# Weight and first-expert loads issued from ScalarE's queue at the head of a layer in place of SyncE's

## The chip, the cores and the metric

One Trainium2 chip, 8 NeuronCores, each running the same program on one batch element; nothing is exchanged between cores. The metric is the device time of the slowest core, in microseconds (us). Each core has TensorE (PE; its weight loads are PEld), VectorE (DVE), ScalarE (ACT), GpSimd (POOL) and SyncE (SP). Queue names such as SPq are the sequencers that issue DMAs.

## The reference, cut to what matters

For each batch element of 512 tokens by 256 features, three attention layers of 16 heads by 16 features and two mixtures of experts, all in float32:

```
x = x + tanh(g0) * cross_attention(layernorm(x), ctx, mask)        # layer 0
x = x + tanh(g1) * ffn(layernorm(x))                               # layer 1 + "swiglu"
      h = x + attention(rmsnorm(x)); h + moe_8_experts_top2(rmsnorm(h))
x = x + tanh(g2) * cross_attention(layernorm(x), ctx)              # layer 2
x = x + tanh(g3) * lora_experts_top2(layernorm(x))                 # "lora"
```

Each attention is softmax(q k^T / 4) v per head, then an output projection.

## The kernel before, in words

A float32 product is made from high and low parts, each a float32r array: the high part is a rounded copy, the low part the rest. So each layer's three weight matrices K, Q, V (256 KB each) are loaded into `w_raw`, split by POOL into `w_part` (`split_weights`, L543 and L545), and used. `w_raw` has one buffer; layer n+1 may be loaded into it when POOL has split layer n's (the semaphore `w_low` has reached 3(n+1)).

Attention of a layer goes in this order. PE makes K and Q (`task`, L631), ACT takes the high part (`take`, L918 and L932) and DVE the low part into `qk_part`. Then SP copies them within SBUF into `q_stack` and `k_stack` (`load_stack`, L380): 16 heads in four groups g of four, per group three copies of Q and three of K of 128 KB each, 24 in a layer, of which POOL issues two in layers 0 and 1 (L502). Each copy writes 16 partitions. With them go constant rows (`load_fill` L386, `set_ones` L393).

The loop over `STEPS` then runs two passes over the 64 units (16 heads by 4 tiles of 128 queries). Unit i of the first pass is a score matmul (L726) and a DVE maximum over it (L1190). After 16 units a group's maxima are split, transposed by PE (L653, task N, for group 0 at step 18), taken to `max_rows` by ACT (L942), whose tile the trace calls gates_t, and copied by SP into two rows of `q_stack` (`load_max`, L402, 16 KB). The second pass starts 24 steps (`LAG`) behind: at step 24 PE waits for `max_loaded[0]`, then makes the transposed scores with the maximum already taken off (L742), which ACT turns into exponentials (L992) and PE weighs V with (L796). `keep_clock` matmuls (L758) fill early steps. PE takes its instructions in order, so while it waits at step 24, steps 25 and later of the first pass wait too.

SP's program is one list, in order: first the inputs and layer 0's weights; then per layer the fills and stack copies, `load_max(layer, 0)`, the loads in question, and `load_max` of groups 1 to 3; in layer 1 experts 1 to 7 follow. Expert 0 (1,536 KB) goes to `raw0`, a buffer nobody used before, and is first read at the end of layer 1 (`high_weights(-1)`).

ACT's `attention(layer)` starts with the takes of the `before` list (layer 0: C, T, K, Q, V; layer 1: T, Q, K) and then enters the loop.

Of the kernel before, what the change touches and what calls it, by code (L numbers as in the profile page):

```python
# [46 lines left out]
LAYERS = 3  # L47
# [29 lines left out]
KINDS_W = ("K", "Q", "V")  # L77
# [97 lines left out]
def build(nc, ins, out_d):  # L175
# [53 lines left out]
    w_raw = sb("w_raw", [P, 3, NC, D])  # L229
# [27 lines left out]
    raw = [raw0[:, :], probs_flat[:, 0:RAW], probs_flat[:, RAW:2 * RAW]]  # L257
# [34 lines left out]
    w_loaded = {k: sem(f"w_loaded_{k}") for k in KINDS_W}  # L292
    raw_loaded = [sem(f"raw_loaded{i}") for i in range(3)]
# [66 lines left out]
    @block.sync  # L360
    def _(sp):
        def load_w(layer, kind):
            m = KINDS_W.index(kind)
            after(sp, w_low, 3 * layer)
            sp.dma_start(w_raw[:, m], ins["att_w"][layer, m]).then_inc(w_loaded[kind], 16)

        def load_stack(layer, op, g):

            dst, order = ((q_stack, Q_ORDER), (k_stack, K_ORDER))[op]
            c, rows = g // (CH // GH), slice(GROUP * (g % (CH // GH)), GROUP * (g % (CH // GH)) + GROUP)  # L370
            task = (layer, "QK"[op], c)
            masked = op == 1 and layer == 0
            for part in range(2):
                if part == 0:
                    sp.wait_ge(*((k0_high, c + 1) if masked else (x_act, x_act_of(task))))
                else:
                    sp.wait_ge(*((k0_low, c + 1) if masked else (x_dve, x_dve_of(task))))
                for r in range(len(order)):
                    if order[r] == part and (layer, op, g, r) not in STACKED_BY_POOL:
                        sp.dma_start(dst[HD * r:HD * r + HD, GH * g:GH * g + GH, :].bitcast(F32),  # L380
                                     qk_part[rows, op, part, c, :].bitcast(F32)).then_inc(stack_loaded[g], 16)

        def load_fill(c, which):
            after(sp, exped, which * UNITS)
            rows = slice(FILL_ROW, FILL_ROW + 2)
            sp.dma_start(k_stack[rows, CH * c:CH * c + CH, :].bitcast(F32),  # L386
                         fill_rows[FILL_AT:FILL_AT + 2, which:which + 1, :].bitcast(F32).broadcast_to([2, CH, S])
                         ).then_inc(fill_loaded[c], 16)

        def set_ones(stack, row, heads, signal):  # L390

            count = heads.stop - heads.start
            sp.dma_start(stack[row:row + 2, heads, :].bitcast(F32),  # L393
                         fill_rows[FILL_AT:FILL_AT + 2, 2:3, :].bitcast(F32).broadcast_to([2, count, S])).then_inc(signal, 16)

        def load_max(layer, g):

            if g < NG - 1:
                sp.wait_ge(x_act, x_act_of((layer, "N", g)))
            else:  # L400
                sp.wait_ge(x_dve, x_dve_of((layer, "N", g)))
            sp.dma_start(q_stack[MAX_ROW:MAX_ROW + 2, GH * g:GH * g + GH, :].bitcast(F32),  # L402
                         max_rows.bitcast(F32)).then_inc(max_loaded[g], 16)

        def load_expert(e):
            if e >= 3:
                sp.wait_ge(e_low_pool, e_pool_count(e - 3, BLOCKS - 1))
                sp.wait_ge(e_low_dve, e_dve_count(e - 3, BLOCKS - 1))
            elif e >= 1:
                sp.wait_ge(pv_done, 2 * NG * NT)  # L410
            sp.dma_start(raw[e % 3], ins["exp_w"][e]).then_inc(raw_loaded[e % 3], 16)

        sp.dma_start(mask_b[:, :], ins["mask"]).then_inc(mask_loaded, 16)
        sp.dma_start(consts[:, 0:CONST_FIRST], ins["consts"][:, 0:CONST_FIRST]).then_inc(const_loaded, 16)
        sp.dma_start(x_res[:, :, :], tiles_of(ins["x"])).then_inc(x_loaded, 16)
        sp.dma_start(c_in[:, :, :], tiles_of(ins["ctx"])).then_inc(ctx_loaded, 16)
        for kind in KINDS_W:
            load_w(0, kind)
        sp.dma_start(consts[:, CONST_FIRST:], ins["consts"][:, CONST_FIRST:]).then_inc(rest_loaded, 16)
        for n in range(LAYERS):  # L420
            sp.dma_start(wo[:, n], ins["att_w"][n, 3]).then_inc(wo_loaded, 16)

        for layer in range(LAYERS):
            if layer == 0:

                sp.wait_ge(fill_made, 5)
                sp.wait_ge(k_set, 1)
                load_fill(0, 0)
                sp.wait_ge(q_set, 1)
                set_ones(q_stack, FILL_ROW, slice(0, CH), ones_set[0])  # L430
                for g in range(2):
                    load_stack(0, 1, g)
                    load_stack(0, 0, g)
                sp.wait_ge(k_set, 2)
                load_fill(1, 0)
                sp.wait_ge(q_set, 2)
                set_ones(q_stack, FILL_ROW, slice(CH, H), ones_set[1])
                for g in range(2, NG):
                    load_stack(0, 1, g)
                    load_stack(0, 0, g)  # L440
            elif layer == 1:
                for c in range(NC):
                    load_fill(c, 1)
                for g in range(NG):
                    load_stack(1, 0, g)
                    load_stack(1, 1, g)
            else:
                sp.wait_ge(y_made, E0 * NT)
                set_ones(k_stack, MAX_ROW, slice(0, H), k_ones_set)
                for g in range(2):  # L450
                    load_stack(2, 1, g)
                sp.wait_ge(q_set, 3)
                for g in range(NG):
                    if g >= 2:
                        load_stack(2, 1, g)
                    load_stack(2, 0, g)
            load_max(layer, 0)
            if layer + 1 < LAYERS:
                for kind in KINDS_W:
                    load_w(layer + 1, kind)  # L460
            if layer == 0:
                load_expert(0)
            for g in range(1, NG):
                load_max(layer, g)
            if layer == 1:
                for e in range(1, E0):
                    load_expert(e)
                sp.wait_ge(e_low_pool, e_pool_count(6, BLOCKS - 1))
                sp.wait_ge(e_low_dve, e_dve_count(6, BLOCKS - 1))
                sp.dma_start(raw0[:, 0:NC * FF], ins["lora_w"][0]).then_inc(lora_loaded, 16)  # L470
                sp.dma_start(raw0[:, NC * FF:2 * NC * FF], ins["lora_w"][1]).then_inc(lora_loaded, 16)
        stores = ((0, 2), (2, 3), (3, 4))
        for start, stop in stores:
            sp.wait_ge(out_made, stop)
            sp.dma_start(tiles_of(out_d)[:, start:stop, :], y_out[:, start:stop, :]).then_inc(out_stored, 16)
        sp.wait_ge(out_stored, 16 * len(stores))
# [434 lines left out]
    def _(act):  # L911
# [59 lines left out]
        def attention(layer):  # L971
# [9 lines left out]
            for kind, i, _ in before[layer]:  # L981
                if kind != "C":
                    take(layer, kind, i)
            for i in range(STEPS):
                e = i - LAG
                if 0 <= e < UNITS:
                    n = UNITS * layer + e
                    at = n // GH
                    act.wait_ge(kq_scored, n + 1)
                    if e % GH == 0:  # L990
                        after(act, pv_done, at - 2)
                    act.activation(probs[:, at % 3, e % GH, :], ps[:, E_BANK[e], :], ACT.Exp, scale=SCALE).then_inc(exped, 1)  # L992
                if i in O_COPY_AT and O_COPY_AT.index(i) != DVE_GROUP:
                    g = O_COPY_AT.index(i)
                    act.wait_ge(pv_done, NT * (NG * layer + g + 1))
                    if layer or g:
                        act.wait_ge(x_made, x_index[((NG * layer + g - 1) // NG, "O", (g - 1) % NG)] + 1)
                    act.activation(o_raw[:, :], ps[:, PV_BANKS[g], :], ACT.Copy).then_inc(pv_taken, 1)
                if (layer, i) == (1, O_AT[NG - 1]):
                    act.wait_ge(exped, 2 * UNITS)  # L1000
                    for _ in high_weights(-1):
                        pass
                for kind, k, _ in during[layer].get(i, ()):
                    take(layer, kind, k)
# [386 lines left out]
```

## Time and profile before

| | us |
|---|---|
| median of 3 runs | 480.31 (480.26 to 481.23) |
| profiled execution, span of the slowest core (core 0) | 466.6 |
| spans of the 8 cores in it | 463.9 to 466.6 |
| PE busy | 421.8 (90%) |
| DVE busy | 301.6 (65%) |
| ACT busy | 195.4 (42%) |
| POOL busy | 136.9 (29%) |

The span runs from the first to the last instruction of the program on a core; a run's time also takes in what lies ahead of and behind it, 13.7 us between the median of the runs and this span (the page gives no time of its own for the profiled execution). Layer 0 lies at about 20 to 114 us of the span, layer 1 at 118 to 206, the eight experts at 206 to 354, layer 2 at 354 to 439, the low-rank experts to the end.

### The profile page before, as it was taken

How to read it: one execution, taken by the hardware profiler on the slowest of the kernel's cores; microseconds unless marked ns; L12 is line 12 of the kernel's file. 1: busy time of each engine (PE TensorE's matmuls, PEld its weight loads, DVE VectorE, ACT ScalarE, POOL GpSimd, SP SyncE). 2: the span in 40 equal slices, each digit the busy share in tenths (PEclk: the TensorE clock that was granted, in tenths of full speed). 3: DMA queues.
4: the chain of work that ended last, by engine and by line, in shares of the span. 5: the costliest groups of instructions: out<-in, count | busy, mean ns of one | idle time of the engine just before them, and what ended most of it. 6: DMA issues, size and time to landing. Idle time of an engine off the chain costs nothing.

```text
span 466.6 us, 6155 instructions; the slowest of 8 cores (463.9 to 466.6 us)
## 1 busy us (share of the span) xinstructions
PE 421.8 (90%) x2274; PEld 305.2 (65%) x2274; DVE 301.6 (65%) x577; ACT 195.4 (42%) x358; POOL 136.9 (29%) x103
## 2 busy tenths in 40 slices
PE   5488599999866999999899999999989699999996
PEld 5375465546655645477688888888879375553766
DVE  6936778723557787145867777777767499871445
ACT  1330067774300776845533234223212117678242
POOL 6653540000500400043445456455246500000002
PEclk9687979999979899999899999999999769999998
DMA  7249920000399100061023123210201990000001
GB/s 192 98 71 121 175 117 0 2 3 7 53 121 132 38 1 2 3 194 78 17 119 135 42 94 136 94 44 1 90 1 49 121 109 1 3 0 4 0 2 45
DMA packets 11140, 29.34 MB, mean 63 GB/s; under 512 B 1670, under 2 KB 3462, under 8 KB 10086
## 3 DMA queue, kind: packets, MB, share of 16 engines
q1 hardware_dynamic: 10918, 28.42, 29.0%
q0 software_dynamic: 192, 0.52, 0.8%
q8 instruction: 18, 0.29, 0.3%
q14 instruction: 12, 0.10, 0.1%
HBM read 18.52 MB, written 0.52 MB: 41 GB/s over the span
## 4 chain that ended last, share of the span: by engine, by line
PE 77%; DVE 9%; DMA 8%; issue 2%; ACT 2%; SPq 0%; POOL 0%; DVEq 0%
PE ps L815 17%; PE ps L726 12%; PE ps L742 11%; PE ps L832 10%; PE ps L796 10%; PE ps L758 4%; DMA q_stack<-gates_t 4%; DMA q_stack<-qk_part 3%; DVE neg_max L1190 2%; PE ps L631 2%; DMA k_stack<-qk_part 1%; PE ps L618 1%; PE ps L660 1%; PE ps L780 1%; PE ps L868 1%
## 5 line engine op out<-in xcount | busy, mean ns | idle before, releaser
L1190 DVE TENSOR_REDUCE neg_max<-ps 128x1 f32<-128x512 f32 x192 | 120.1, 682 | 39.0 <-PE ps L726 38.5
L992 ACT ACTIVATE probs<-ps 128x512 f32<-128x512 f32 x192 | 101.4, 599 | 49.4 <-PE ps L742 48.5
L726 PE MATMUL ps<-k_stack,q_stack 126*128 126x512 f32 x192 | 91.4, 504 | 13.8 <-DMA q_stack<-qk_part 7.7
L742 PE MATMUL ps<-q_stack,k_stack 128*128 128x512 f32 x192 | 75.9, 431 | 9.0 <-DMA q_stack<-gates_t 9.0
L726 PEld LDWEIGHTS ps<-k_stack,q_stack 126*128 126x128 f32 x192 | 41.3, 217 | 49.8 <-DVE neg_max L1190 26.0
L742 PEld LDWEIGHTS ps<-q_stack,k_stack 128*128 128x128 f32 x192 | 36.6, 197 | 31.7 <-ACT probs L992 15.8
L1019 ACT ACTIVATE o_t<-ps 128x512 f32<-128x512 f32 x32 | 19.1, 597 | 84.0 <-PE ps L815 84.0
L796 PE MATMUL ps<-probs,v_aug 128*32 128x512 f32 x384 | 51.1, 605 | 0.6 <-ACT probs L992 0.6
L815 PE MATMUL ps<-x_part,k_stack 128*128 128x512 f32 x192 | 47.2, 395 | 0.0
L815 PE MATMUL ps<-x_part,q_stack 128*128 128x512 f32 x192 | 46.6, 392 | 0.0
L758 PE MATMUL ps<-consts 128*128 128x128 f32 x254 | 39.6, 297 | 5.0 <-DMA consts<-in_consts 5.0
L758 PEld LDWEIGHTS ps<-consts 128*128 128x128 f32 x254 | 39.0, 213 | 6.9 <-DMA consts<-in_consts 5.0
L815 PEld LDWEIGHTS ps<-x_part,k_stack 128*128 128x128 f32 x192 | 35.7, 192 | 6.8
L815 PEld LDWEIGHTS ps<-x_part,q_stack 128*128 128x128 f32 x192 | 35.1, 188 | 7.2 <-ACT x_part L928 0.2
L832 PE MATMUL ps<-q_stack 128*128 128x256 f32 x128 | 26.5, 290 | 2.3 <-DVE q_stack L1261 2.3
L593 POOL TENSOR_TENSOR k_stack<-probs,q_stack 128x512 fp32r<-128x512 f32 x2 | 3.0, 1516 | 84.3 <-ACT q_stack L1036 84.3
L832 PE MATMUL ps<-k_stack,qk_part 128*128 128x256 f32 x192 | 25.2, 283 | 1.3 <-POOL qk_part L574 1.3
L832 PEld LDWEIGHTS ps<-k_stack,qk_part 128*128 128x128 f32 x192 | 24.7, 191 | 2.4 <-POOL qk_part L574 1.5
L832 PEld LDWEIGHTS ps<-q_stack 128*128 128x128 f32 x128 | 21.7, 197 | 3.3 <-issue 2.7
L563 POOL TENSOR_TENSOR q_stack<-raw,q_stack 128x512 fp32r<-128x512 f32 x6 | 8.4, 1430 | 42.8 <-ACT q_stack L968 42.8
L552 POOL TENSOR_SCALAR h_res<-x_res,mean_var,small 128x256 f32<-128x256 f32 x4 | 4.8, 1214 | 53.7 <-DVE x_norm L1078 53.6
L1275 DVE TENSOR_TENSOR o_raw<-o_t,ps 128x512 f32<-128x512 f32 x16 | 11.0, 687 | 14.8 <-PE ps L815 14.8
(170 smaller groups left out, 586.1 us busy)
## 6 DMA issues: line engine op xcount, KB each, us to landing
probs<-in_exp_w SPq DMA_DIRECT2D x5, 1536.0 KB, 7.5
raw<-in_exp_w SPq DMA_DIRECT2D x3, 1536.0 KB, 8.2
k_stack<-qk_part SPq DMA_DIRECT2D x34, 128.0 KB, 7.9
q_stack<-qk_part SPq DMA_DIRECT2D x34, 128.0 KB, 8.6
w_raw<-in_att_w SPq DMA_DIRECT2D x9, 256.0 KB, 7.5
raw<-in_lora_w SPq DMA_DIRECT2D x2, 512.0 KB, 3.9
wo<-in_att_w SPq DMA_DIRECT2D x3, 256.0 KB, 8.0
x_res<-in_x SPq DMA_DIRECT2D x1, 512.0 KB, 7.0
```

The costliest lines, as they stand in the source:

```text
L563: pool.tensor_tensor(e_part[n % 2][1][:, block_cols(i)], raw[n % 3][:, block_cols(i)], e_part[n % 2][0][:, block_cols(i)].bitcast(F32), AL ...
L631: last = pe.matmul(out, w_part[wp][:, m, c, tile(i)], data[ap][:, c, :], start=n == 0, stop=n == 5)
L726: pe.matmul(ps[:, M_BANKS[i % len(M_BANKS)], :], q_stack[0:MAX_ROW, h, t * P:t * P + P], k_stack[0:MAX_ROW, h, :], start=True, stop=True). ...
L742: pe.matmul(ps[:, E_BANK[e], :], k_stack[:, GH * g + j, kt * P:kt * P + P], q_stack[:, GH * g + j, :], start=True, stop=True).then_inc(kq_ ...
L758: pe.matmul(ps[:, PV_BANKS[0], 0:P], ident, ident, start=True, stop=True)
L796: last = pe.matmul(ps[VW * j:VW * j + VW, PV_BANKS[g], :], v_aug[:, kt, GH * g + j, :], probs[:, at % 3, j, :], start=kt == 0, stop=kt == ...
L815: last = pe.matmul(dst[:, f % 2, :], part(e, wp, which)[:, c * FF + f * P:c * FF + f * P + P], x_part[ap][:, c, :], start=k == 0, stop=k == 5)
L832: last = pe.matmul(ps_y[:, t % 2, 0:D], hid_part[e % 2][ap][:, f, t * P:t * P + P], part(e, wp, 2)[:, f * D:f * D + D], start=k == 0, stop ...
L992: act.activation(probs[:, at % 3, e % GH, :], ps[:, E_BANK[e], :], ACT.Exp, scale=SCALE).then_inc(exped, 1)
L1019: act.activation(silu[:, f % 2, :], ps_g[:, f % 2, :], ACT.Silu).then_inc(silu_made, 1)
L1190: dve.tensor_reduce(neg_max[:, n // 16 % 2, t, j:j + 1], ps[:, M_BANKS[i % len(M_BANKS)], :], AX.X, ALU.max, negate=True).then_inc(maxed, 1)
L1275: dve.tensor_tensor(hid[f % 2][:, :], silu[:, f % 2, :], ps_u[:, f % 2, :], ALU.mult)
```

## The change

The three weight loads of the next layer, and in layer 0 the load of expert 0, are taken out of SP's list, where they stood behind `load_max(layer, 0)`, and are issued by ACT between the last take of the `before` list and the first step of the loop. The wait on `w_low` goes with them. Sizes, sources, targets and semaphores are the same.

```diff
@@ sync, in the loop over layers
             load_max(layer, 0)
-            if layer + 1 < LAYERS:
-                for kind in KINDS_W:
-                    load_w(layer + 1, kind)
-            if layer == 0:
-                load_expert(0)
             for g in range(1, NG):
                 load_max(layer, g)
@@ scalar, attention(layer)
             for kind, i, _ in before[layer]:
                 if kind != "C":
                     take(layer, kind, i)
+            if layer + 1 < LAYERS:
+                for m, kind in enumerate(KINDS_W):
+                    act.wait_ge(w_low, 3 * (layer + 1))
+                    act.dma_start(w_raw[:, m], ins["att_w"][layer + 1, m]).then_inc(w_loaded[kind], 16)
+            if layer == 0:
+                act.dma_start(raw[0], ins["exp_w"][0]).then_inc(raw_loaded[0], 16)
             for i in range(STEPS):
```

## Rows read from the trace of the kernel before

**Rows 1.** The page: its head, and the share of DMA busy in 40 slices.

```profile
span 466.6 us, 6155 instructions; the slowest of 8 cores (463.9 to 466.6 us)
...
DMA  7249920000399100061023123210201990000001
```

**Rows 2.** The chain that ended last: start us, us, what (layers 0, 1, 2).

```profile
30.11 6.76 DMA q_stack<-qk_part
...
51.24 7.47 DMA q_stack<-gates_t
...
125.00 6.81 DMA k_stack<-qk_part
...
144.98 6.54 DMA q_stack<-gates_t
...
382.86 2.41 DMA q_stack<-gates_t
```

**Rows 3.** PE's waits, 36 to 60 us: us in total, times, longest.

```profile
PE ps L742 <- DMA q_stack<-gates_t: 4.8, 1, 4.8
```

**Rows 4.** PE's waits, 120 to 155 us.

```profile
PE ps L726 <- DMA k_stack<-qk_part: 5.6, 1, 5.6
PE ps L742 <- DMA q_stack<-gates_t: 3.9, 1, 3.9
```

**Rows 5.** Timeline of SP's queue, 0 to 60 us: start us, us to issue.

```profile
33.86 1.87 SPq L380 DMA_DIRECT2D q_stack<-qk_part  x3
...
43.44 1.88 SPq L380 DMA_DIRECT2D q_stack<-qk_part  x3
...
51.95 1.44 SPq L365 DMA_DIRECT2D w_raw<-in_att_w  x3
53.43 0.43 SPq L411 DMA_DIRECT2D raw<-in_exp_w  x1
```

**Rows 6.** Timeline of SP's queue, 122 to 148 us.

```profile
136.03 1.88 SPq L380 DMA_DIRECT2D k_stack<-qk_part  x3
...
145.68 1.45 SPq L365 DMA_DIRECT2D w_raw<-in_att_w  x3
```

**Rows 7.** Windows: length, engines' busy us, granted PE clock, DMA share, GB/s.

```profile
36.00:56.00 20.00, 16.32 (x59) 11.29 (x59) 16.19 (x27) 1.35 (x3) 9.84 (x11) 0.83 1.09 125
57.00:62.00 5.00, 3.25 (x8) 2.58 (x9) 1.66 (x3) 1.79 (x3) 2.58 (x4) 0.50 0.92 362
136.00:150.00 14.00, 11.48 (x62) 8.84 (x60) 12.85 (x23) 1.74 (x4) 0.00 (x0) 1.00 1.10 122
151.00:154.00 3.00, 2.43 (x7) 1.94 (x8) 1.49 (x3) 1.67 (x3) 0.66 (x2) 0.74 0.59 208
```

**Rows 8.** DMA queues, 126 to 128 us: packets, MB, share (q0 POOL's).

```profile
q0 software_dynamic: 39, 0.13, 58.2%
q1 hardware_dynamic: 64, 0.10, 45.5%
```

**Rows 9.** DMA queues, 130 to 132 us.

```profile
q1 hardware_dynamic: 157, 0.26, 111.6%
```

**Rows 10.** DMA issues, 35 to 35.5 us: KB each, median us to landing.

```profile
q_stack<-qk_part SPq DMA_DIRECT2D x2, 128.0 KB, 8.3
```

**Rows 11.** DMA issues, 52 to 54 us.

```profile
raw<-in_exp_w SPq DMA_DIRECT2D x1, 1536.0 KB, 10.7
w_raw<-in_att_w SPq DMA_DIRECT2D x3, 256.0 KB, 7.4
```

**Rows 12.** Timeline of ACT, 20 to 66 us: start, us, [idle before].

```profile
33.64 0.60 ACT L937 ACTIVATE v_aug<-ps 128x512 f32<-128x512 f32 x1 [0.84 <-PE ps L641]
42.82 0.38 ACT L944 ACTIVATE gated_bias<-ps 128x256 f32<-128x256 f32 x1 [8.59 <-PE ps L649]
```

**Rows 13.** Timeline of ACT, 108 to 160 us.

```profile
126.30 0.60 ACT L932 ACTIVATE qk_part<-ps 128x512 fp32r<-128x512 f32 x1 [0.76 <-PE ps L631]
134.83 0.39 ACT L937 ACTIVATE v_aug<-ps 128x256 f32<-128x256 f32 x1 [7.93 <-PE ps L641]
```

**Rows 14.** Timeline of POOL, 28 to 75 us.

```profile
50.67 2.37 POOL L535 TENSOR_TENSOR x_res<-x_res,gated_bias 128x1024 f32<-128x1024 f32 x1
59.25 0.61 POOL L543 CAST w_part<-w_raw 128x512 fp32r<-128x512 f32 x1 [6.22 <-DMA w_raw<-in_att_w]
```

**Rows 15.** Timeline of PE, 20 to 66 us: steps 16 and 24 of layer 0.

```profile
47.67 0.47 PE L726 MATMUL ps<-k_stack,q_stack 126*128 126x512 f32 x1
...
53.49 0.49 PE L726 MATMUL ps<-k_stack,q_stack 126*128 126x512 f32 x1
```

## The prediction

> **What bounds the kernel now.** I read the chain of waits first, then the engine that waits, then the DMA engines in those stretches. The page puts the span at 466.6 us and shows the DMA engines idle in most slices but full at the head of each layer [rows 1]. The chain there is not arithmetic: at the head of layer 0 it runs through a stack copy (6.76 us) and then through the 16 KB copy of group 0's maxima (7.47 us from issue to landing); in layer 1 through the same pair (6.81 and 6.54 us); in layer 2 the maxima's copy takes only 2.41 us [rows 2]. PE stands idle for it 4.8 us in layer 0 and 3.9 us in layer 1, and another 5.6 us at layer 1's first stack copy [rows 3, 4]. These waits are on the path: the kernel waits for DMA at exactly the places that the edit touches.
>
> The question is why 16 KB take 7 us. What stands right behind that copy in SP's queue are the moved loads [rows 5, 6], so they look guilty. But look at what stands ahead. The last stack copies of layer 0 are issued by 45.3 us, and the windows show the 16 engines full (share 1.09) from 36 to 56 us, before a byte of the loads can have gone, since they are issued from 51.95 [rows 5, 7]. In that stretch they move only 125 GB/s; when the stack copies are out, the loads go at 362 GB/s [rows 7]. Layer 1 shows the same: share 1.10 at 122 GB/s from 136 to 150 us, loads issued from 145.68 [rows 6, 7]. So the maxima's copy waits for a backlog of stack copies ahead of it in its own queue, and the loads behind it mostly fill engines that are coming free.
>
> **The change, part by part.**
>
> Removed from SP: seven issues, 1.44 + 0.43 us in layer 0 and 1.45 us in layer 1 [rows 5, 6]. Behind them on SP stand only the maxima's copies of groups 1 to 3, which are produced a whole group later. Gain 0; if something did stand there, at most 3.3 us.
>
> Added to ACT: seven issues of about the same length, some 2 us in layer 0 and 1.5 us in layer 1. In layer 0 ACT ends its last take at 34.24 and has nothing until 42.82 (idle 8.59); in layer 1 it ends at 126.90 and has nothing until 134.83 (idle 7.93) [rows 12, 13]. Cost 0, hidden in these idles; without them it would be those 2 and 1.5 us. The waits on w_low that come along are already met: layer 0's V, which ACT has just taken, needed the same splits, and layer 1's were made around 59 to 65 us, beginning with the split at 59.25 [rows 14]. Nothing queues behind them.
>
> POOL's split of the next layer's weights, which now waits 6.22 us for the load [rows 14], comes earlier by some 6 us in layer 0. Nobody awaits it before the next layer: 0.
>
> The transfers themselves. This is where the time is. They begin at about 34 us rather than 52, and at 127 rather than 146. At both moments the engines already have more stack copies than they can move, and the path waits for the end of that backlog. The loads now go on ACT's queue beside SP's. What they take from the engines, the stack copies and the maxima's copy behind them get later. Price of it, from both sides:
> - Upper end, full price: every byte is served at the loads' own rate and the backlog stands still meanwhile. Layer 0: 3 x 256 + 1,536 KB = 2.36 MB at 362 GB/s [rows 7, 11] = 6.5 us. Layer 1: 0.79 MB = 2.2 us. Sum 8.7 us.
> - Lower end, 0: the stack copies leave the engines at a third of the rate that the loads reach, so they are held by something that the loads (all 128 partitions, where a stack copy writes 16) need not share. A gain is not excluded either; it is a rival below.
> - The nearest row where two queues meet is the head of layer 1: from 126 to 128 us POOL's two copies move 39 packets beside SP's 64; alone, from 130 to 132, SP's queue moves 157 [rows 8, 9]. The second queue is no filler of gaps: SP's falls to 41%. These copies write as few partitions as SP's, so the loads should be somewhat cheaper per packet. I take two thirds of full price: 4.3 us in layer 0, 1.5 us in layer 1.
>
> Is this delay on the path? Layer 0: step 24 is reached at 53.98 and waits until 58.7 [rows 2, 3, 15], so whatever delays the landing adds to it one for one. Group 1's stack, issued by 35.73 [rows 5], lands some 8.3 us after issue [rows 10], about 43.7, and step 16 needs it at 47.67 [rows 15]: 4.0 us of room, just used up by the 4.3, but a wait there is swallowed by the longer one at step 24, and the two don't add. Layer 1: PE already waits both for group 0's stack and for the maxima [rows 4]; both get later by the same backlog, and again they don't add.
>
> The clock: in layer 1 PE's wait is short enough that part of the first 3 us after it still runs at the full 2.4 GHz (granted mean 0.74 in 151 to 154 us; in layer 0, after the longer wait, 0.50, the 1.2 GHz level) [rows 7]. With a longer wait that part is lost: at most 0.24 x 3 = 0.7 us; I take 0.2.
>
> Sum: 4.3 + 1.5 + 0.2 = 6.0 us. The profiled span goes from 466.6 to 472.6; the median of the runs lies 13.7 us above the span, in a part that the edit does not touch: 480.3 + 6.0 = 486.3 us.
>
> On the rate I weigh one rule. The trace shows the stack copies, SBUF to SBUF, at 125 GB/s with all engines full [rows 7]. The Trainium skill (DMA: Bandwidth & Descriptors, section "Where 436 GB/s comes from") puts the ceiling for SBUF to SBUF at the fabric's 435 GB/s; by that, 24 copies of 128 KB would be through in an estimated 7 us, no backlog would be left at 51 us, and the loads behind the maxima's copy would be left as its only brake, which is the faster rival below. The trace does not agree in this kernel.
>
> **The rivals.**
>
> *Faster: the loads behind are the brake.* If engines that work on several transfers at once let 2.25 MB issued right behind slow the 16 KB copy, then taking them away gives layers 0 and 1 the 2.41 us of layer 2: 7.47 - 2.41 + 6.54 - 2.41 = 9.2 us on paper, of which PE can take back no more than its idle, 4.8 + 3.9 = 8.7 us [rows 2 to 4]: 471.6 us. It decides if the stack copies have landed by about 52 us. For it: layer 2, the only layer without loads, is the only one with a short landing. Against it: the engines are full at the low rate until 56 us and 150 us [rows 7], and in the new place the loads lie ahead. Chance 0.09.
>
> *No change: the loads ride in the slack.* If what holds the stack copies to a third of the rate is their narrow target, engines could serve loads between without delay; 480.3 us. Against it: SP's fall to 41% beside POOL [rows 8, 9]. The rule of the Trainium skill that DMAs of all issuing engines end on the same 16 engines and that spreading them saves only the sequencer's time (DMA: Bandwidth & Descriptors, "Issuing engines are not separate DMA queues") would also give about this, as the only saving is issue time that nobody awaits. Chance 0.11.
>
> *Slower by more: full price or above.* The expert's long rows hold an engine longer per turn than a stack row, so the stack copies may lose more than the average, and the maxima's copy with them: 8.7 us and the 0.7 of the clock, 489.7 us. For it: at the head of layer 1 POOL's 0.13 MB cost SP's queue 93 of 157 packets, 1.2 us [rows 8, 9], more than 362 GB/s would make it. Chance 0.18.
>
> **How the numbers follow.** The forecast, a slowdown between a fifth and all of full price (482 to 489), has 0.62. A difference under 0.2%, about 1 us, can hardly be told from no change here. Slower by over 0.2%: 0.62 + 0.18 = 0.80; within: 0.11; faster: 0.09. The range leaves out the faster and the no-change case, 0.20 together, and holds the rest: 481.5 to 490.
>
> **What would show it.** Right: in layers 0 and 1 the maxima's copy lands later than 58.7 and 151.5 us, PE's idle for it grows to about 9 and 5 us, the windows from 36 us on show more than 125 GB/s, and the quick tail at 362 GB/s is gone. POOL's split starts at about 53 us. Layer 2 and the experts keep their lengths. Wrong: a landing of 2 to 3 us for the maxima in layers 0 and 1 (the faster rival), or landings that do not move while the loads show in the early windows (the slack).

## The result, and the profile after

The changed kernel takes 486.18 us (median, 485.97 to 487.2) where the kernel before takes 480.26 in the same measurement: a ratio of 1.0139, 95% interval 1.012 to 1.0159, or 5.9 us slower. Forecast were 486.3 us.

In several executions of either kernel some cores run at a lower granted clock than others and set the time (484.3 us of the 486.18 are the span of the slowest core, at 0.892), so core 0 is read below, which has 0.942 in the trace of after and 0.941 in that of before.

The cores of the profiled execution of after: span and granted clock.

```profile
core 0: 472.7 us, clock 0.942
...
core 6: 485.4 us, clock 0.887
```

Core 0's span grew from 466.6 to 472.7 us, by 6.1 us. Its chain of waits, core 0 after: start us, us, what.

```profile
30.00 6.69 DMA q_stack<-qk_part
...
51.06 13.08 DMA q_stack<-gates_t
...
131.00 6.74 DMA k_stack<-qk_part
...
152.16 6.87 DMA q_stack<-gates_t
...
387.60 3.61 DMA q_stack<-gates_t
```

Beside [rows 2]: the maxima's copy of layer 0 is issued at the same time (51.06 against 51.24) and lands at 64.14 in place of 58.71, 5.4 us later. Layer 1's first stack copy starts 6.0 us later than before, and its maxima land at 159.03 in place of 151.52, 7.5 us later. In layer 2 the copy is issued 4.7 us later than before and lands 5.9 us later, so its longer 3.61 us add nothing to the 6.0 us by which that layer is late. In layer 0 the maxima land right behind the last stack copy. That copy is issued at about 44.7 us before and lands 13.4 us later, at about 58.1; DMA issues of before, 44.9 to 45 us:

```profile
q_stack<-qk_part SPq DMA_DIRECT2D x1, 128.0 KB, 13.4
```

After, it is issued at about 44.1 us and lands 19.8 us later, at about 63.9; core 0, 44.5 to 44.6 us:

```profile
q_stack<-qk_part SPq DMA_DIRECT2D x1, 128.0 KB, 19.8
```

PE's waits, core 0 after, 36 to 68 us:

```profile
PE ps L737 <- DMA q_stack<-gates_t: 10.4, 1, 10.4
```

and 110 to 165 us:

```profile
PE ps L721 <- DMA k_stack<-qk_part: 5.5, 1, 5.5
PE ps L737 <- DMA q_stack<-gates_t: 4.2, 1, 4.2
PE ps L648 <- DVE max_parts L1200: 1.0, 1, 1.0
```

Against [rows 3, 4], the wait in layer 0 has grown from 4.8 to 10.4 us, that in layer 1 from 3.9 to 4.2, and a wait of 1.0 us for DVE is new. Where the DMA time went shows in the windows, core 0 after (columns as in [rows 7]):

```profile
38.00:44.00 6.00, 5.73 (x13) 3.50 (x12) 4.77 (x9) 0.38 (x1) 0.73 (x1) 0.58 1.07 193
44.00:50.00 6.00, 5.52 (x27) 4.24 (x28) 5.93 (x11) 0.38 (x1) 5.13 (x5) 1.00 1.06 288
51.00:60.00 9.00, 2.82 (x14) 2.06 (x13) 4.06 (x7) 0.04 (x1) 7.35 (x7) 0.82 1.08 125
61.00:64.00 3.00, 0.00 (x0) 0.00 (x0) 0.00 (x0) 0.00 (x0) 0.00 (x0) 0.50 0.14 30
```

The engines are as full as before, but from 38 to 50 us they move 193 and 288 GB/s instead of 125: the loads go through there. At 51 us, when the maxima are ready, they fall back to the 125 GB/s of stack copies that were put off, and the quick tail at 362 GB/s [rows 7] is gone. Split by queue, core 0 after, 44 to 50 us (q10 is ACT's, q1 SP's):

```profile
q10 hardware_dynamic: 141, 1.52, 92.0%
q1 hardware_dynamic: 134, 0.21, 13.9%
```

SP's queue moves 0.21 MB in these 6 us; alone it moved 0.26 MB in 2 us [rows 9]. In packets the two queues are nearly even, 141 to 134, but one of q10's carries some 11 KB and one of q1's 1.6 KB (MB by packets), and q10's take 92.0% of the engines' time. Group 2's first stack copy is the one that stands behind the loads. Issued at about 37 us, it landed 8.0 us after issue before; DMA issues of before, 37.1 to 37.6 us:

```profile
k_stack<-qk_part SPq DMA_DIRECT2D x1, 128.0 KB, 8.0
```

and 15.1 us after issue in core 0 after, 37.0 to 37.6 us:

```profile
k_stack<-qk_part SPq DMA_DIRECT2D x1, 128.0 KB, 15.1
```

What was put at nothing: ACT's timeline, core 0 after, shows the seven issues in its idle, and its next work on time.

```profile
33.54 1.52 ACTq L982 DMA_DIRECT2D w_raw<-in_att_w  x3
35.09 0.64 ACTq L984 DMA_DIRECT2D raw<-in_exp_w  x1
42.66 0.38 ACT L939 ACTIVATE gated_bias<-ps 128x256 f32<-128x256 f32 x1 [8.53 <-PE ps L644]
...
132.31 2.38 ACTq L982 DMA_DIRECT2D w_raw<-in_att_w  x3
140.75 0.38 ACT L932 ACTIVATE v_aug<-ps 128x256 f32<-128x256 f32 x1 [7.85 <-PE ps L636]
```

The issues start while ACT's last take is still running, and PE's product, not ACT, ends the idle behind them.

### The profile page after: what moved, and what is told of

The parts are those of the page before. It is cut to its first block, busy times and chain, and to the rows that moved or that the text cites. A ratio compares the mean times of both kernels' runs of the same rounds, so it can differ in the third digit from the quotient of the medians.

```text
span 485.4 us, 6155 instructions; the slowest of 8 cores (470.3 to 485.4 us)
## 1 busy us (share of the span) xinstructions
PE 435.7 (90%) x2274; PEld 314.8 (65%) x2274; DVE 302.6 (62%) x577; ACT 197.6 (41%) x358; POOL 137.2 (28%) x103
## 4 chain that ended last, share of the span: by engine, by line
PE 77%; DMA 9%; DVE 9%; issue 2%; ACT 2%; SPq 0%; POOL 0%; DVEq 0%
PE ps L810 17%; PE ps L721 11%; PE ps L737 11%; PE ps L791 10%; PE ps L827 9%; DMA q_stack<-gates_t 5%; PE ps L753 4%; DMA q_stack<-qk_part 2%; DVE neg_max L1191 2%; PE ps L626 2%; DMA k_stack<-qk_part 1%; PE ps L648 1%; PE ps L775 1%; PE ps L655 1%; PE ps L613 1%
## 5 line engine op out<-in xcount | busy, mean ns | idle before, releaser
L993 ACT ACTIVATE probs<-ps 128x512 f32<-128x512 f32 x192 | 103.3, 600 | 62.6 <-PE ps L737 61.5
L721 PE MATMUL ps<-k_stack,q_stack 126*128 126x512 f32 x192 | 94.9, 524 | 12.5 <-DMA q_stack<-qk_part 7.3
L737 PE MATMUL ps<-q_stack,k_stack 128*128 128x512 f32 x192 | 79.5, 450 | 14.9 <-DMA q_stack<-gates_t 14.9
L721 PEld LDWEIGHTS ps<-k_stack,q_stack 126*128 126x128 f32 x192 | 43.6, 231 | 49.8 <-DVE neg_max L1191 27.5
L737 PEld LDWEIGHTS ps<-q_stack,k_stack 128*128 128x128 f32 x192 | 39.4, 212 | 38.9 <-ACT probs L993 17.0
L791 PE MATMUL ps<-probs,v_aug 128*32 128x512 f32 x384 | 55.2, 650 | 0.4 <-ACT probs L993 0.4
L753 PE MATMUL ps<-consts 128*128 128x128 f32 x254 | 40.7, 303 | 4.9 <-DMA consts<-in_consts 4.9
L753 PEld LDWEIGHTS ps<-consts 128*128 128x128 f32 x254 | 40.3, 219 | 6.7 <-DMA consts<-in_consts 4.9
```

The source lines that it names most:

```text
L721: pe.matmul(ps[:, M_BANKS[i % len(M_BANKS)], :], q_stack[0:MAX_ROW, h, t * P:t * P + P], k_stack[0:MAX_ROW, h, :], start=True, stop=True). ...
L737: pe.matmul(ps[:, E_BANK[e], :], k_stack[:, GH * g + j, kt * P:kt * P + P], q_stack[:, GH * g + j, :], start=True, stop=True).then_inc(kq_ ...
L753: pe.matmul(ps[:, PV_BANKS[0], 0:P], ident, ident, start=True, stop=True)
L791: last = pe.matmul(ps[VW * j:VW * j + VW, PV_BANKS[g], :], v_aug[:, kt, GH * g + j, :], probs[:, at % 3, j, :], start=kt == 0, stop=kt == ...
```

## The experiments

Two chips were used. On the first (the first four runs) the kernel before takes 479.83 us, on the second 468.3 to 468.4. The expectations name times against some 480 us, so on the second chip their differences are what counts. The first four have no interval; their differences are between medians of 4 to 7 executions. Landings are from issue to landing of group 0's maxima, on cores at a granted clock over 0.93.

**1. The weights alone, and 2. expert 0 alone, on ACT's queue.**

```diff
 # against the changed kernel. 1: act, as in the change, without expert 0; sync:
             load_max(layer, 0)
+            if layer == 0:
+                load_expert(0)
 # 2: act, as in the change, without the weights; sync:
             load_max(layer, 0)
+            if layer + 1 < LAYERS:
+                for kind in KINDS_W:
+                    load_w(layer + 1, kind)
```

Expected of 1: 

> Only the three weight loads of a layer are issued by ACT; expert 0 stays on SP behind the maxima's copy. Turn-taking theory (the loads take DMA turns from the backlog of stack copies, and the maxima's copy of group 0 waits at the end of that backlog): layer 0's share of the loss falls with the bytes from 5.5 to about 2 us, layer 1 keeps its 1.5 us, so about 483.8 us; the maxima's copy lands some 9.5 us after issue in layer 0. Rival (any second queue costs about the same, whatever it carries): about 486.

Expected of 2: 

> Only expert 0 is issued by ACT in layer 0; the weights stay on SP. Turn-taking theory: about 3.5 to 4.3 us in layer 0 and nothing in layer 1, so about 484 us; the maxima's copy lands about 11 us after issue in layer 0 and as before (6.5 us) in layer 1; the losses of this run and of the one with the weights alone add up to that of the whole change. Rival (the 12 KB rows hold the engines beyond their bytes): over 5 us, and the two runs don't add up.

Measured: 484.26 us (about 4.4 over before) and 482.99 (about 3.2 over). The chain of 1, core 2:

```profile
50.99 9.93 DMA q_stack<-gates_t
...
148.80 6.93 DMA q_stack<-gates_t
```

and of 2, core 2:

```profile
50.65 11.41 DMA q_stack<-gates_t
...
148.08 6.54 DMA q_stack<-gates_t
```

Layer 0's landing, 7.79 us on this core before, grows by 2.1 us for 0.79 MB and by 3.6 us for 1.57 MB; on core 3, 7.93 before, by 2.7 and 3.1 (10.66 and 11.03 us). With all 2.36 MB it grew by 5.6 us on core 0. So a second queue does not cost the same whatever it carries, and long rows are not dearer for their bytes: 2.0 to 2.3 us per MB for the expert and 2.7 to 3.5 for the weights, as against the 2.8 that 362 GB/s would make. The delay is not in proportion to the bytes, and a fixed part in it is not excluded. The times add up to 7.6 us, more than the 5.9 of the whole; that excess is not explained.

**3. The loads later.** They stay on SP, behind the maxima of group 1.

```diff
             load_max(layer, 0)
-            ... the loads ...
+            load_max(layer, 1)
+            ... the loads ...
-            for g in range(1, NG):
+            for g in range(2, NG):
                 load_max(layer, g)
```

Expected: 

> The loads stay on SP but stand behind the maxima's copy of group 1 in place of group 0, so that nothing is queued behind the first copy while it is under way. Backlog theory: the first copy still lands 6 to 7.5 us after issue in layers 0 and 1, and the time stays within 1 us of 480.3. Rival (the loads right behind are the brake): it lands after about 2.4 us, and the time falls to about 472.

Measured: 478.72 us, about 1.1 under before. The chain, core 0:

```profile
49.91 6.54 DMA q_stack<-gates_t
...
142.91 6.21 DMA q_stack<-gates_t
```

With nothing queued behind it the copy still takes 6.2 to 6.5 us. The loads right behind it cost about 1 us in both layers together; number 11 tests whether the other 4 us over layer 2's 2.41 [rows 2] are what stands ahead.

**4. The same moment, on SP's own queue.**

```diff
                 for g in range(2):
                     load_stack(0, 1, g)
                     load_stack(0, 0, g)
+                for kind in KINDS_W:
+                    load_w(1, kind)
+                load_expert(0)
                 sp.wait_ge(k_set, 2)
...
                     load_stack(1, 1, g)
+                    if g == 0:
+                        for kind in KINDS_W:
+                            load_w(2, kind)
... (the loads behind load_max(layer, 0) are gone)
```

Expected: 

> The loads are issued at about the moment of the change, but on SP's own queue: in layer 0 between the stack copies of groups 1 and 2, in layer 1 behind those of group 0. Bytes-ahead theory: full price, since the queue is served in order: 5.5 to 6.5 us in layer 0 and about 2 us in layer 1, so 487 to 488.5 us, with group 0's stack of layer 1 and group 1's of layer 0 on time. Rival (it is the second queue, taking turns, that does the harm): near 480 to 482.

Measured: 484.33 us, about 4.5 over before; the maxima of layer 0 land 11.6 and 13.0 us after issue, on cores 2 and 3:

```profile
50.33 11.62 DMA q_stack<-gates_t
```

```profile
48.84 12.97 DMA q_stack<-gates_t
```

The two stacks are on time: on core 2 PE waits 5.5 us for layer 1's first one, as before, and for none at step 16 of layer 0. The rival (the harm is in the second queue) falls for the 4.5 us; the remaining 1.4 of the change's 5.9 could be the queue's. The size was set too high: most of the loss of the change, not more than it.

**5. and 6. The maxima from ACT's queue**, in the kernel before and in the changed one. ACT's queue has nothing else in it in 5.

```diff
 # act, take(); load_max(layer, 0) leaves SP
             last.then_inc(x_act, 1)
+            if (kind, i) == ("N", 0):
+                act.wait_ge(x_act, x_act_of((stage, kind, i)))
+                act.dma_start(q_stack[MAX_ROW:MAX_ROW + 2, 0:GH, :].bitcast(F32), max_rows.bitcast(F32)).then_inc(max_loaded[0], 16)
```

Expected of 5: 

> The kernel before, with one edit: the 16 KB copy of group 0's maxima is issued by ACT, right behind its take, on a queue that is empty; the loads stay on SP. If the copy waits for the backlog of its own queue, it now takes turns and lands 2.5 to 4 us after issue; PE's idle for it falls from 4.8 and 3.9 us to under 1.5 us each in layers 0 and 1, and the time to 472 to 475 us. If it waits for the engines as such, it lands after 6 us or more and the time stays at 480. If the stacks of groups 1 and 2 are the next to be late, part of the gain shows up as a wait for them.

Expected of 6: 

> The changed kernel, with the same edit. The loads are ahead of the copy in ACT's queue but mostly gone by the time of its issue (expert 0 landed at 53.5 us in the changed kernel). If the whole loss of the change ran through the wait of the maxima's copy behind the delayed stack copies, the loss vanishes: 473 to 477 us, within 3 us of the kernel before with the same edit. If the loss has another way (late stacks, the clock), it stays 4 us or more above that kernel.

Measured: ratio to before 1.0088 (1.0074 to 1.0102) and 1.0139 (1.0123 to 1.0155). Number 5 is slower, not faster, though the queue it uses is empty. Its chain, core 0:

```profile
51.44 8.76 DMA q_stack<-gates_t
...
146.69 7.96 DMA q_stack<-gates_t
```

and its DMA queues, 52 to 58 us, where only SP's q1 moves anything:

```profile
q1 hardware_dynamic: 642, 1.25, 108.3%
```

and 58 to 60 us:

```profile
q10 hardware_dynamic: 10, 0.02, 2.3%
```

The copy is issued at 51.44 and not one of its packets moves before 58. With `load_max` gone from SP's list, the loads go out right behind the stack copies, at 45.5 us, so this run also put 2.36 MB in front of the copy. My theory that the backlog is that of the copy's own queue fell here. The order of issue is not kept strictly either: the maxima land at 60.20, expert 0, issued 4.2 us before them at 47.23, at about 64.1; DMA issues, 40 to 51 us:

```profile
raw<-in_exp_w SPq DMA_DIRECT2D x1, 1536.0 KB, 16.9
```

In 6 the landing is 12.2 us on core 0 and the loss against before stays: nothing is gained by the queue. It is 2.4 us above number 5, under the 3 us that were expected if the loss vanished, but only because number 5 had itself lost.

**7. to 10. POOL's queue, and the two confounded things apart.** Number 7 is the kernel before with the maxima copied by POOL, 8 is number 3 with the maxima by ACT, 9 is number 3 with the maxima by POOL, 10 the changed kernel with the maxima by POOL.

```diff
 # pool; load_max(layer, 0) leaves SP (7, 9, 10); so in layers 1 and 2
+        def first_maxima(layer):
+            pool.wait_ge(x_act, x_act_of((layer, "N", 0)))
+            pool.dma_start(q_stack[MAX_ROW:MAX_ROW + 2, 0:GH, :].bitcast(F32), max_rows.bitcast(F32)).then_inc(max_loaded[0], 16)
+        first_maxima(0)
         bias_residual(0, 0)
         split_weights(1)
```

Expected of 7: 

> The kernel before, with group 0's maxima copied from POOL's queue in place of SP's; the loads stay on SP and go out right behind the stack copies. The run with ACT's queue showed the copy's first byte 7 us after issue although nothing of ACT's was ahead, so my first theory (an own queue gets turns at once) fell. New theory: SP's and ACT's DMAs are served in the order of issue across both queues, and only POOL's queue gets turns beside them: the copy lands 3 to 4.5 us after issue, PE's wait for it falls by 3 us or more in layers 0 and 1, and the time is 4 to 8 us under the kernel before. Rival (busy engines serve every queue in the order of issue): it lands after 7 to 9 us and the time is as with ACT's queue, 3 to 4 us above the kernel before.

Expected of 8: 

> The loads stand on SP behind group 1's maxima, and group 0's maxima are copied from ACT's queue: ahead of the copy are stack copies alone, all of SP's queue. Order-of-issue theory: the queue makes no difference, it lands about 6 us after issue as in the run with the loads later, and the time is that run's, some 1 us under the kernel before. Rival (the loads ahead of it, and not the stack copies, held ACT's copy): it lands after 2.5 to 4 us, and the time falls by 5 us or more.

Expected of 9: 

> The loads stand on SP behind group 1's maxima, and group 0's maxima are copied from POOL's queue: the version that should beat both kernels. If POOL's queue gets turns: landing 3 to 4 us after issue, the time 5 to 8 us under the kernel before. If not: some 1 us under it, as with the loads later alone.

Expected of 10: 

> The changed kernel with group 0's maxima copied from POOL's queue. If the loss of the change is the longer backlog ahead of the maxima's copy, a copy that passes the backlog gives it back: within 2 us of the kernel before with the same edit. If the loss has another way too (late stacks at steps 16 and 32), that shows as a new wait of PE at a score matmul, and it stays 3 us or more above.

Measured, as ratios to before: 7 1.0109 (1.009 to 1.0128), 8 0.9987 (0.9971 to 1.0002), 9 1.0031 (1.001 to 1.0051), 10 1.0153 (1.0127 to 1.018). The chain of 7, core 0:

```profile
49.59 8.79 DMA q_stack<-gates_t
...
144.84 8.34 DMA q_stack<-gates_t
```

and of 8, core 0:

```profile
51.48 6.25 DMA q_stack<-gates_t
...
143.99 5.49 DMA q_stack<-gates_t
```

Number 8 settles what 5 left mixed: with stack copies alone ahead, ACT's copy takes 6.25 us, SP's took 6.54 in number 3. The queue makes no difference that can be seen; the stack copies issued earlier, on another queue, do. POOL's queue does not pass the backlog either (8.79 us in 7, 6.76 in 9): that theory fell too, and no queue tried passes it. 10 agrees (11.90 us); its time is 2.1 us above number 7's, between the two bounds that were expected. Number 9 also missed its other expectation: it is 0.3% slower than before, not some 1 us faster; why was not found.

**11. and 12. A shorter line ahead of the maxima.** Number 11 is number 3 with group 3's six stack copies behind the maxima, in layers 0 and 1; 12 is the changed kernel with that edit.

```diff
-                for g in range(2, NG):
+                for g in range(2, NG - 1):     # layer 1: range(NG - 1)
...
             load_max(layer, 0)
+            if layer < 2:
+                load_stack(layer, 1 - layer, NG - 1)
+                load_stack(layer, layer, NG - 1)
```

Expected of 11: 

> The kernel with the loads behind group 1's maxima, and in layers 0 and 1 group 3's six stack copies issued behind group 0's maxima in place of ahead of them (they are first needed at step 48). Backlog theory, now without regard to the queue: six copies at about 1.05 us each leave the way of the maxima's copy, which lands 2.5 to 3.5 us after issue in both layers; PE's idle for it falls from 4.8 and 3.9 us to under 1 us each; with the clock, 6 to 9 us under the kernel before. Rival (what is issued behind a copy slows it as well, since the engines are shared): it lands after 5 us or more, and the gain stays under 3 us.

Expected of 12: 

> The changed kernel with the same edit of group 3's stack copies. Backlog theory: the loads of the change and the stack copies stand in one line ahead of the maxima's copy, so taking six copies out brings its landing in layer 0 from 13.1 to about 7 us after issue and in layer 1 from 6.9 to about 2.5 us: 0 to 3 us under the kernel before, and 5 to 7 us above the run with the same edit and the loads later. Rival (the loads hold the maxima by something else than their place in the line): it stays over 4 us above the kernel before.

Measured: number 11 takes 458.01 us against 468.29, a ratio of 0.9767 (0.9747 to 0.9788); it beats both kernels. PE's waits in it, core 0, 36 to 68 us, which is all there is (the first is group 0's stack copy, for which PE waited 3.3 us before as well, though [rows 3] does not show it):

```profile
PE ps L730 <- DMA q_stack<-qk_part: 3.4, 1, 3.4
PE ps L657 <- DVE max_parts L1203: 0.5, 1, 0.5
PE ps L730 <- DVE neg_max L1194: 0.2, 1, 0.2
```

The wait for the maxima is gone, in layer 1 too (they land 2.41 and 2.49 us after issue). SP's timeline shows that group 3's copies now follow the maxima, core 0, 36 to 66 us:

```profile
50.34 0.66 SPq L402 DMA_DIRECT2D q_stack<-gates_t  x1
51.05 1.83 SPq L380 DMA_DIRECT2D k_stack<-qk_part  x3
52.93 1.88 SPq L380 DMA_DIRECT2D q_stack<-qk_part  x3
```

and are no wait of PE's. PE no longer idles there, and its granted clock stays at the 2.4 GHz level (windows of 11, core 0), where before, after the idle, it was 0.50 of that from 57 to 62 us [rows 7]:

```profile
54.00:60.00 6.00, 6.00 (x26) 2.79 (x26) 5.82 (x12) 4.86 (x9) 0.00 (x0) 1.00 0.68 77
```

So the span falls by more than the waits: on core 0 from 466.6 to 454.9, 11.7 us, of which the two idles are 8.7. In the median it is 10.3 us, where 6 to 9 were expected.

Number 12 comes out at 0.9991 (0.9981 to 1.0001): the same edit on the changed kernel gives back the change's loss and no more, and leaves it 10.3 us above number 11, where 5 to 7 were expected. Layer 1 did as expected (2.49 us). Layer 0 missed: 10.56 us in place of about 7. The stack copies of group 2, still ahead of the maxima, had themselves been put off; the last of them, DMA issues of 12, core 0, 39.3 to 39.4 us:

```profile
q_stack<-qk_part SPq DMA_DIRECT2D x1, 128.0 KB, 20.1
```

It is issued at about 39.1 us and lands at about 59.2, so taking out the copies behind it could not bring the maxima to 57; they land 1 us behind it, at 60.3. Group 3's copies, issued behind the maxima from 50.43 us on, move in the same stretch: the first lands 6.8 us after issue, at 57.2, ahead of the maxima. So here the rival of 11, that what is issued behind slows as well, is not excluded; how much of the 10.56 us it makes no run separates.

## Why the prediction was right, and where not

*The bound.* That PE waits at step 24 for a copy behind a backlog of stack copies, and not for the loads behind it, was right: number 3 takes the loads away from behind it and gains 1.1 us, number 11 takes stack copies away from ahead of it and gains 2.3%. But the text says "a backlog of stack copies ahead of it in its own queue", and that the maxima's copy is caught in SP's line. That part was wrong: numbers 5, 7 and 8 give it another queue, and it lands no earlier. Why an empty queue is held by the others' backlog stays open. The window from 36 to 56 us, cited as before any byte of the loads, reaches 4 us past their issue at 51.95; the reading holds without them, as from 50 to 52 us the share was 1.08 at 119 GB/s.

*The faster rival* had its 1 us in number 3, of the 8.7 on paper. *No change* fell with the 5.4 us of layer 0. The Trainium skill's rule on issuing engines (DMA: Bandwidth & Descriptors, "Issuing engines are not separate DMA queues") is that their DMAs all run on the same 16 engines and only issue time is saved. The trace agrees: with two queues moving the engines are as full as with one (share 1.06 against 1.09). The move was not free all the same, since the moment of issue moved with it. The same page of the Trainium skill, in "Queues, rings and completion order", has each DMA engine go round the queues that have work, a packet at a time. The changed kernel agrees from 44 to 50 us (141 packets of q10 to 134 of q1). Number 5 does not show it: no packet of the copy on ACT's queue moves for 6.5 us after its issue, while SP's q1 moves 642 from 52 to 58 us.

*The sum* was right as a total (6.0 us forecast, 6.1 on core 0) and off in its terms, which happened to cancel:

- Layer 0's transfers: 4.3 forecast, 5.4 measured (58.71 to 64.14), five sixths of full price and not two thirds. The rate that I doubted, 362 GB/s for all 2.36 MB, was nearly right. "Somewhat cheaper per packet" missed for the expert: from 44 to 50 us its 141 packets take 92.0% of the engines' time and SP's 134 take 13.9% (shown above). Group 1's stack lands 11.2 us after issue in place of 8.3, at about 46 us, still ahead of step 16, where PE has no new wait.
- By the start of layer 1 the chain is another 0.6 us late (131.00 against 125.00). Most of it comes in the first 7 us behind the wait, where PE's granted clock is 0.50 from 64 to 70 us and was 0.60 from 58.7 to 65 us before; the sum had a term of the clock for layer 1 alone. No run separates this.
- Layer 1: 1.5 forecast, 1.5 measured (7.5 less the 6.0 that it starts late).
- Given back, and not foreseen: 1.5 us in the experts. Before, the granted clock dips in the experts at about 230 us, on all eight cores; windows of before, core 0:

```profile
230.00:236.00 6.00, 5.40 (x23) 4.83 (x24) 3.22 (x5) 0.78 (x2) 2.53 (x2) 0.72 0.60 219
```

After, the same stretch, 7.5 us later, has no dip on three of the four cores (0, 1, 4, 5) whose mean granted clock is over 0.93; core 0:

```profile
237.50:243.50 6.00, 5.36 (x34) 4.89 (x35) 3.85 (x7) 1.64 (x3) 3.00 (x2) 1.00 0.74 235
```

The experts are 1.5 us shorter there. On core 4, which has the dip after as well, they keep their length and the span is 6.7 us longer than before. What decides this was not found. "Layer 2 and the experts keep their lengths" missed by this. The 0.2 us of the clock in layer 1 cannot be told apart from these.

*What was put at nothing.* SP's and ACT's issues cost nothing, as said. POOL's split begins at 52.80 in layer 0, as forecast, and is free there. In layer 1, of which the prediction says nothing, it is not. The split now runs from 146.28 us on, into the moment when DVE splits group 0's maxima. DVE's timeline before,

```profile
143.15 0.17 DVE L1197 CAST max_parts<-neg_max 128x16 fp32r<-128x16 f32 x1
143.36 0.17 DVE L1199 TENSOR_TENSOR max_parts<-neg_max,max_parts 128x16 fp32r<-128x16 f32 x1
```

and after, core 0, with POOL's timeline beside it:

```profile
149.16 1.06 DVE L1198 CAST max_parts<-neg_max 128x16 fp32r<-128x16 f32 x1
150.25 0.52 DVE L1200 TENSOR_TENSOR max_parts<-neg_max,max_parts 128x16 fp32r<-128x16 f32 x1
```

```profile
148.90 1.29 POOL L540 TENSOR_TENSOR w_part<-w_raw,w_part 128x512 fp32r<-128x512 f32 x1
150.13 0.61 POOL L538 CAST w_part<-w_raw 128x512 fp32r<-128x512 f32 x1
```

Two DVE instructions of 0.17 us take 1.06 and 0.52, and PE waits 1.0 us for them (shown above), so its idle for the copy itself grows to 4.2 us and not to the 5 that the prediction names. It costs the end nothing only because the maxima's copy has to wait for the backlog anyway. Each of the two ends 0.03 us after the POOL instruction beside it (150.19 and 150.74). The other runs bear POOL's split out as the reason: in numbers 1, 4 and 12, where it runs beside them, the first takes 1.04 to 1.08 us, whether ACT's queue carries the weights (1, 12) or SP's (4); in numbers 2, 3 and 11, where the split comes later, it takes 0.17 to 0.18.

*The 13.7 us* between span and median I took for time around the span. It is not: the execution of after that took 486.18 us has a slowest core of 484.3, so only 1.9 us lie around the span. The difference carried over all the same.

## What to carry to other kernels

When a small copy is late, look at what was issued before it and not only at what stands behind it: a window with the DMA engines full ahead of the issue tells the two apart. A load that nobody awaits belongs behind the copies on the path in the order of issue; another engine's queue does not take it out of their way. And the cure for a long line is to take out of it what is needed late: six stack copies put behind the maxima, together with the loads one group later, were worth 2.3%, where no choice of queue was worth anything.

## What the runs showed of the hardware that I had not expected

- A 16 KB copy on ACT's empty queue moved no packet until more than 6 us after its issue, while SP's queue was backlogged. On POOL's queue, with stack copies alone ahead, it took 6.76 us to land, as on SP's (6.54).
- Beside expert 0's load SP's queue fell to 0.21 MB in 6 us, from 0.26 MB in 2 us alone, though its stack copies leave the engines at a third of the rate that loads reach. I had expected some of that slack to carry loads.
- Two DVE instructions on SBUF operands of 16 columns took 1.06 and 0.52 us in place of 0.17 each beside POOL's split, and ended with POOL's instructions; the maxima, which DVE reads from PSUM, took 5.46 us for nine both times.
